# A seam with R, Q, V and H interleaved in another order, and layer tables written in single operations

## The chip, the cores and the metric

The kernel runs on one core of one Trainium2 chip. The metric is device time of one execution in microseconds (us). Its engines are TensorE (PE in the profile; PEld is its weight load), VectorE (DVE), ScalarE (ACT), GpSimd (POOL) and SyncE (SP, which only issues DMAs here). Each engine runs its own instructions in order and waits on semaphores for the others.

## What is computed

The input is 16 images of 32 x 32 pixels with 128 channels, taken as 16 x 1024 tokens. Three parts follow one another, each added to its input:

```
x = x + conv_attention(groupnorm(x))             # 8 heads of 16, windows of 64 tokens
t = t + four_layers(layernorm(t))                # the part that matters here
t = t + experts(layernorm(t))                    # 2 of 8 experts for each image

def layer(x, i):                                 # odd layers: x rolled by 32 tokens
    x = x + swin(ln1(x), ...)                    # windows of 64 tokens, 8 heads of 32
    h = ln2(x) @ W1.T + b1                       # 128 -> 256
    h = relu(depthwise_conv3(h) + bdw)
    return x + h @ W2.T + b2                     # 256 -> 128

def swin(x, ...):                                # for each window and head
    content = (q + rcb) @ k.T / sqrt(32)
    rel     = (q + rpb) @ rel_k.T                # 127 positions, rel_k = pos @ Wrel.T
    attn    = softmax(content + rel_shift(rel))
    return (attn @ v) @ Wout.T + bout
```

## The kernel before

Two images are one pair (2048 tokens in four blocks of 512); there are 8 pairs. The four layers run as 4 x 8 = 32 attentions. Between two of them lies a seam, in which the end of one pair (output projection, second norm, feed-forward) and the start of the next (transposes, Q, K, V, relative logits) are interleaved. The order of a seam is written out by hand in the string BETWEEN (L83), and every engine walks through the same list and does its own share of each job (`pe_start`, `pe_end`, `act_start`, `act_end`, `dve_start`, `dve_end`, `pool_end`). A letter is a kind of job, the digit is its block or part:

- T transposes a normalized block of the next pair; O and A are output transposes and the output projection with its residual addition; N is the second norm; X transposes its result.
- Q makes q and k of a block (two matmuls of 512 columns into banks 0 and 1, or 2 and 3); ScalarE evicts it in three operations (L849, L853, L859).
- V makes values (banks 0 to 3 in turn); ScalarE (L866) and VectorE (L1115) copy them, V0 to V5 by both engines, V6 and V7 by ScalarE alone.
- H is the first feed-forward product (bank 6 or 7), evicted by ScalarE (L943). M is the depthwise convolution: one multiply on GpSimd (L1471), two operations on VectorE (L1222, L1225). Y is the relu on ScalarE (L948). F is the second product (bank 4 or 5, L480 and L534), added to the residual xr by VectorE (L1231).
- P and p split q of channels 0 to 127 and 128 to 255 into three bf16 parts: step 0 (L1127) needs the q eviction of the fourth Q of its half; steps 1 and 3 also make ScalarE issue two DMAs each (L882); step 4 is two casts (L1149). p4 is done by VectorE in step 0 of attention.
- R makes 16 positions of relative logits for a pair of heads: 48 small matmuls (L552, 32 columns) into bank 0, evicted by ScalarE into relT (L887). There are 16 R; five lie in the seam, the others in attention at the steps of REL_AT. All use bank 0, so an R waits for the eviction of the one before it (`rel_taken`).
- B exists in the last layer only: it adds the input of the four layers (tile tt, in the room of relT0, loaded by SP after T3) to xr. ScalarE evicts R0 into relT0 only after all B are done.

An attention has steps n = 0 to 18. In each, TensorE makes the bias transposes (L588), the scores (L604), the transposes of the probabilities (L616) and the values (L629) of different blocks; VectorE finds the maximum (L1157) and subtracts it (S, L1161), then scales the outputs (L1172, L1174); ScalarE takes the exponential (L927). Into steps 6 to 9 falls VectorE's statistics of the next pair's input (L1038, L1043), into 13 to 16 its normalization (L1071) and the first output transposes (L476, bank 0).

At a layer change (three times) the attention of the last pair also makes the next layer's tables. At n = 5 TensorE multiplies positions by Wrel (`pe_relk`); at n = 6 VectorE splits the keys (`dve_rel_parts`, 5 operations) and the bias rows (`dve_row_parts`, 8) into bf16 parts; at n = 13 it writes 12 table pieces (`dve_rel_tables`, L1255 and L1262). Ahead of the seam TensorE waits for them (`R_ready`).

In the last layer the attention of pair p also prepares the expert input of pair p - 1: statistics at n = 2 to 5 (`dve_ustats`), normalization in xr at n = 7 to 10 (`dve_unorm`, L1064), sums by GpSimd (`pool_usum`, L1444 to L1448), and at n = USUM_AT = 12 two matmuls that end the sums (`pe_usum`, L712). SP stores xr and loads the next xr after that.

Of the kernel before, what the change touches and what calls it, by code (L numbers as in the profile page):

```python
# [18 lines left out]
ALU = mybir.AluOpType  # L19
# [15 lines left out]
H = 8  # L35
# [36 lines left out]
def jobs(names):  # L72
# [49 lines left out]
def build(nc, x, conv_w, conv_cols, conv_row, att_w, ffn_w, cols, rows, wrel, pos, head_mask, group_avg, eye,  # L122
# [6 lines left out]
    with ExitStack() as ctx:  # L129
# [281 lines left out]
        def pe_start(pe, it, lt, job, k, after=False):  # L411
# [19 lines left out]
            if job == "Q":  # L431
# [105 lines left out]

        def pe_rel(pe, it, lt, n):
# [96 lines left out]
        def pe_attention(pe, it, lt, following=False, next_layer=None, p=None):  # L635
# [6 lines left out]
            for n in range(NSTEP + 3):  # L642
# [241 lines left out]
        def act_rel(act, lt, n):  # L884
# [3 lines left out]
                                 ps[0][:, :].rearrange("p (t w) -> p w t", w=NW), ACT.Copy)\  # L888
# [131 lines left out]
        def dve_row_parts(dve, halves, own):  # L1020

            r, t, dst = row[:, 0:halves, :], bpart[:, 0:halves, :], brow_next[:, 0:halves, :]
            for i in range(3):
                own.made(nc.vector.tensor_copy(t, r))
                own.wait()
                own.made(nc.vector.tensor_copy(dst[DH * i:DH * (i + 1)], t[DH * i:DH * (i + 1)]))
                own.wait()
                if i < 2:
                    own.made(nc.vector.tensor_tensor(r, r, t, ALU.subtract))
                    own.wait()  # L1030
# [121 lines left out]
        def dve_attention(dve, own, it, lt, following, next_layer=None, p=None):  # L1152
            for n in range(NSTEP + 3):
# [47 lines left out]
        def dve_end(dve, own, it, lt, job, k, p=None):  # L1201
# [33 lines left out]
        def dve_rel_parts(dve, l, own):  # L1235

            dve.wait_ge(relk_taken, l + 1)
            keys = relk[:, :, 0:NPOS]
            rest = relr[:, :, 0:NPOS]
            own.made(nc.vector.tensor_copy(part[0], keys))  # L1240
            own.wait()
            own.made(nc.vector.tensor_tensor(rest, keys, part[0], ALU.subtract))
            own.wait()
            own.made(nc.vector.tensor_copy(part[1], rest))
            own.wait()
            own.made(nc.vector.tensor_tensor(rest, rest, part[1], ALU.subtract))
            own.wait()
            own.made(nc.vector.tensor_copy(part[2], rest))
            own.wait()
# [613 lines left out]
```

## Time and profile before

| what | value |
| --- | --- |
| runs | 4722.15 us median of 3 (4719.59 to 4722.88) |
| profiled execution | 4733.1 us, its span 4731.2 us |
| busy: PE, DVE, ACT, POOL | 4307.5, 3680.9, 2187.4, 1050.4 us (91%, 78%, 46%, 22%) |
| weight loads (PEld) | 3454.2 us (73%) |
| HBM | 41 GB/s over the span |
| attentions at the three layer changes | 66.48, 68.88, 68.93 us |

The profile is one execution. A line of its group table gives line, engine, operation, output and input tiles, count, busy time, mean duration of one, and the idle time of the engine just ahead with what ended it. A line of the order of time gives start, duration, engine, line, operation, tiles, shape, count and, in brackets, the idle time ahead with its releaser; the duration of a matmul includes its way through the array, so the next one starts before its end. A line by stretch gives the stretch, its length, the busy time and count of each engine, the granted clock of TensorE (1.00 is 2.4 GHz), the DMA share and GB/s; its last line is the sum and mean over all stretches asked for. The releaser named after a wait is inferred and can be another when several were waited for.

### The profile page before, as it was taken

To read this page: it belongs to the slowest core of one execution; us is meant where nothing else is said; L and a number is where in the kernel's file an instruction comes from. 1 tells how busy PE (TensorE), PEld (TensorE's weight loads), DVE (VectorE), ACT (ScalarE), POOL (GpSimd) and SP (SyncE) were. 2 spreads that over 40 slices of the span, in tenths; PEclk is the share of its full clock that TensorE was granted. 3 is DMA by queue.
4 is the path that set the end of the run, shared out by engine and by line. 5 is a ranking of instruction groups with operands and counts; after the bars stand their busy time and mean duration, and the time that the engine had idled before them with its cause. 6 is when DMAs were issued, how large, how long until landed. Compare 5 with 4: busy or idle time off the path is not lost. (4 is left out here: it accounts for less than half of the span.)

```text
span 4731.2 us, 167210 instructions
## 1 busy us (share of the span) xinstructions
PE 4307.5 (91%) x69348; PEld 3454.2 (73%) x69348; DVE 3680.9 (78%) x8729; ACT 2187.4 (46%) x3902; POOL 1050.4 (22%) x1269
## 2 busy tenths in 40 slices
PE   7999799999998999999989999999998998999687
PEld 5777577777776777777777777777777777777465
DVE  6888778777777877777777877777878888887556
ACT  3334345545544545554444545454444444444333
POOL 4444211111111111111111111111112222222455
PEclk9999799999999999999989999999999999999899
DMA  2222211111121111111211111112121222222253
GB/s 68 71 71 66 53 47 49 51 48 51 47 54 42 51 48 51 48 48 47 54 42 47 49 50 52 48 47 54 42 55 53 58 64 64 64 60 69 65 145 94
DMA packets 401316, 271.03 MB, mean 57 GB/s; under 512 B 20381, under 2 KB 382613, under 8 KB 400629
## 3 DMA queue, kind: packets, MB, share of 16 engines
q1 hardware_dynamic: 380149, 194.00, 14.6%
q10 hardware_dynamic: 20480, 67.13, 5.7%
q8 instruction: 523, 8.57, 0.8%
q14 instruction: 164, 1.34, 0.1%
HBM read 125.01 MB, written 68.94 MB: 41 GB/s over the span
## 5 line engine op out<-in xcount | busy, mean ns | idle before, releaser
L1157 DVE TENSOR_REDUCE mx<-ps 128x8 f32<-128x512 f32 x640 | 439.3, 686 | 426.8 <-PE ps L604 379.3
L552 PE MATMUL ps<-QA,RA 128*128 128x32 bf16 x8192 | 675.0, 177 | 41.4 <-ACT kE L853 25.9
L552 PEld LDWEIGHTS ps<-QA,RA 128*128 128x128 bf16 x8192 | 628.1, 96 | 93.9 <-issue 54.4
L552 PE MATMUL ps<-QC,RC 128*128 128x32 bf16 x8192 | 669.6, 176 | 3.1 <-issue 2.9
L552 PE MATMUL ps<-QA,RB 128*128 128x32 bf16 x8192 | 669.5, 176 | 3.1 <-issue 3.0
L1413 POOL TENSOR_SCALAR rstd<-mv 128x4 f32<-128x4 f32 x320 | 85.1, 266 | 2503.6 <-DVE mv L1043 2311.8
L552 PEld LDWEIGHTS ps<-QA,RB 128*128 128x128 bf16 x8192 | 628.8, 96 | 3.7 <-issue 2.0
L552 PEld LDWEIGHTS ps<-QC,RC 128*128 128x128 bf16 x8192 | 626.7, 96 | 4.5 <-issue 4.4
L927 ACT ACTIVATE PT<-ps 128x512 f32<-128x512 f32 x640 | 381.3, 596 | 490.8 <-PE ps L616 490.8
L629 PE MATMUL ps<-Vd,PT 128*64 128x66 f32 (+1 forms) x10240 | 445.1, 231 | 23.0 <-DVE osb L1174 22.1
L1161 DVE TENSOR_TENSOR S<-ps,mx 128x512 f32<-128x512 f32 x640 | 442.6, 692 | 21.9
L629 PEld LDWEIGHTS ps<-Vd,PT 128*64 128x64 f32 x10240 | 359.4, 140 | 85.9 <-issue 31.9
L616 PE MATMUL ps<-ident,S 128*128 128x128 f32 x2560 | 402.1, 281 | 9.5 <-DVE S L1161 9.5
L887 ACT ACTIVATE xT<-ps 128x512 f32<-128x512 f32 x256 | 153.0, 598 | 538.2 <-PE ps L552 538.2
L604 PE MATMUL ps<-kT,qf 32*64 32x64 f32 x16384 | 388.0, 227 | 0.6 <-issue 0.5
L604 PEld LDWEIGHTS ps<-kT,qf 32*64 32x64 f32 x16384 | 311.2, 136 | 95.2 <-issue 95.2
L1471 POOL TENSOR_SCALAR osb<-work,col 128x1024 f32<-128x1024 f32 x128 | 241.3, 1886 | 556.8 <-ACT work L943 556.8
L887 ACT ACTIVATE relT<-ps 128x512 f32<-128x512 f32 x256 | 154.5, 603 | 431.1 <-PE ps L552 418.0
L1415 POOL TENSOR_TENSOR rstd<-rstd,power 128x4 f32<-128x4 f32 x320 | 332.4, 1039 | 26.7
L522 PE MATMUL ps<-osb,w_ffn 128*128 128x512 f32 x512 | 265.8, 622 | 72.0 <-ACT work L943 71.9
L462 PE MATMUL ps<-w_att,xT 128*128 128x256 f32 (+1 forms) x1280 | 291.9, 367 | 42.7 <-DVE Vd L1115 25.7
L616 PEld LDWEIGHTS ps<-ident,S 128*128 128x128 f32 x2560 | 303.6, 144 | 30.3 <-issue 17.6
(179 smaller groups left out, 9336.1 us busy)
## 6 DMA issues: line engine op xcount, KB each, us to landing
xs<-a_scr SPq DMA_DIRECT2D x64, 512.0 KB, 4.2
xr<-a_scr SPq DMA_DIRECT2D x64, 512.0 KB, 4.3
a_scr<-xr SPq DMA_DIRECT2D x48, 512.0 KB, 3.3
t_scr<-xr SPq DMA_DIRECT2D x32, 512.0 KB, 4.0
QC<-QA ACTq DMA_DIRECT2D x64, 256.0 KB, 3.8
QA<-QA ACTq DMA_DIRECT2D x64, 256.0 KB, 3.4
QC<-kE ACTq DMA_DIRECT2D x64, 256.0 KB, 3.8
QA<-kE ACTq DMA_DIRECT2D x64, 256.0 KB, 3.7
```

What stands on the lines that cost most here:

```text
L462: last = nc.tensor.matmul(ps[k % 4][:, j * cols:(j + 1) * cols], xT[:, n * P:(n + 1) * P], w, start=True, stop=True, skip_group_check=True)
L522: nc.tensor.matmul(ps[6 + k % 2][:, :], w1[c], x2T[:, blk(b)], start=True, stop=True).then_inc(h_ready.sem, 1)
L552: last = nc.tensor.matmul(dst, r[:, hp, 2 * (WIN - 1 - t):2 * (2 * WIN - 1 - t)], q[:, hp // 2, hp % 2, t, :], start=i == 0, stop=i == 2, ...
L604: ins = nc.tensor.matmul(ps[1 + m % 3][WIN * w2:WIN * (w2 + 1), j * P + WIN * h:j * P + WIN * (h + 1)], qf[r, c, w * WIN:(w + 1) * WIN], k ...
L616: last = nc.tensor.transpose(ps[4 + n % 2][:, j * P:(j + 1) * P], S[:, n % 3, j * P:(j + 1) * P], ident[:])
L629: last = nc.tensor.matmul(ps[6 + n % 2][WIN * w2:WIN * (w2 + 1), j * P:j * P + cols], PT[:, n % 2, j * P + WIN * w2:j * P + WIN * (w2 + 1) ...
L887: nc.scalar.activation(relT[hp % 2][:, :, tb * TB:(tb + 1) * TB], ps[0][:, :].rearrange("p (t w) -> p w t", w=NW), ACT.Copy)\
L927: nc.scalar.activation(PT[:, m % 2, :], ps[4 + m % 2][:, :], ACT.Exp).then_inc(pt_taken.sem, 1)
L1157: own.made(nc.vector.tensor_reduce(mx[:, n % 2, :], bank, AX_X, ALU.max))
L1161: nc.vector.tensor_tensor(S[:, n % 3, :].rearrange("p (a s) -> p a s", s=WIN), bank, mx[:, n % 2, :].unsqueeze(2).to_broadcast([P, 8, WIN] ...
L1415: nc.gpsimd.tensor_tensor(part, part, power[:, 0:TPB], ALU.pow).then_inc(done.sem, 1)
L1471: nc.gpsimd.tensor_scalar(yT[i][c], hT[:, c, i * TOK:(i + 1) * TOK], cl(f"dw{c}1"), cl(f"bdw{c}"), ALU.mult, ALU.add).then_inc(mid_ready.s ...
```

## The change

1. The order of the seam. V4 to V7 and H4 to H7 alternate; R0 to R3 stand between and behind Q4 to Q7, and R4 ahead of p3; B0 to B3 stand ahead of P0.
2. The five R of the seam use banks 6 and 7 in turn instead of bank 0 (`rel_bank`, RELS_IN_SEAM = 5). R0 waits for the last H eviction; R2 to R4 wait for the R two before. The values of step 3, which use bank 6, wait for five R evictions.
3. Q4 waits for the V copies whose banks it needs (V4, V5 by ScalarE, and all of VectorE's); Q5 for the rest.
4. Keys and bias rows are split one operation each at steps 6 to 10; the 12 table pieces are written two at each of steps 12 to 17, and the wait for the last R moves to step 12.
5. The sums of the expert input move from step 12 to step 17 (USUM_AT), wait for the fourth output block there, and no longer hold the output transposes of step 13. SP's reload of xr waits for GpSimd's sums instead of TensorE's.
6. B waits for N of its block.

```diff
-               "P3 H2 V2 V3 H3 P4 V4 V5 H4 V6 V7 H5 M0 M1 H6 H7 Q4 Q5 Y0 Y1 Q6 M2 Q7 R0 M3 Y2 B0 B1 B2 B3 "
-               "p0 F0 R1 p1 Y3 F1 R2 p2 F2 R3 p3 F3 R4")
+BETWEEN = jobs("T0 O0 O1 T1 A0 O2 O3 T2 T3 A1 N0 A2 A3 Q0 Q1 X0 Q2 N1 Q3 X1 N2 N3 X2 B0 B1 B2 B3 P0 P1 V0 H0 P2 X3 V1 "
+               "H1 P3 H2 V2 V3 H3 P4 V4 H4 V5 H5 V6 H6 V7 H7 M0 M1 Q4 R0 Q5 Y0 R1 Q6 Y1 M2 R2 Q7 M3 Y2 R3 "
+               "p0 F0 p1 Y3 F1 p2 F2 R4 p3 F3")
...
-USUM_AT = 12
+USUM_AT = 17
...
                 if k == NB:
+                    pe.wait_ge(v_act.sem, v_act.at(it, 6))
+                    pe.wait_ge(v_dve.sem, v_dve.of(it, lt, V_DVE))
+                if k == NB + 1:
                     pe.wait_ge(v_act.sem, v_act.at(it, NW // 4))
-                    pe.wait_ge(v_dve.sem, v_dve.of(it, lt, V_DVE))
...
             if job == "R":
-                if k == 0:
-                    pe.wait_ge(q_taken.sem, q_taken.of(it, lt, CH * NB - 1))
-                if k == 1:
+                if k == 0 and after:
+                    pe.wait_ge(h_taken.sem, h_taken.at(lt - 1, CH * NB))
+                pe_rel(pe, it, lt, k)
+                if k == 4:
                     pe.wait_ge(q_taken.sem, q_taken.of(it, lt, CH * NB))
                     pe.wait_ge(k_taken.sem, k_taken.of(it, lt, CH * NB))
-                pe_rel(pe, it, lt, k)
...
+        def rel_bank(n):
+            return ps[6 + n % 2 if n < RELS_IN_SEAM else 0]
...
-            if n >= 1:
+            if n > RELS_IN_SEAM:
                 pe.wait_ge(rel_taken.sem, rel_taken.at(lt, n))
+            elif 2 <= n < RELS_IN_SEAM:
+                pe.wait_ge(rel_taken.sem, rel_taken.at(lt, n - 1))
...
                 if n == USUM_AT and p:
-                    pe.wait_ge(rel_taken.sem, rel_taken.at(lt, NSTEP))
+                    pe.wait_ge(oT_taken.sem, oT_taken.of(it, lt, NB))
                     pe_usum(pe, p - 1)
...
                     if n == 3 and lt is not None:
+                        pe.wait_ge(rel_taken.sem, rel_taken.at(lt, RELS_IN_SEAM))
...
                     if b == 0:
                         pe.wait_ge(rel_taken.sem, rel_taken.at(lt, NSTEP))
-                        if p:
-                            pe.wait_ge(usum_taken.sem, usum_taken.at(p - 1, 2))
...
                 if next_layer is not None and n == TABLES_AT + 1:
-                    dve_rel_parts(dve, next_layer, own)
-                    dve_row_parts(dve, 2, own)
-                if next_layer is not None and n == NORM_AT:
-                    dve.wait_ge(rel_ready.sem, rel_ready.at(lt, NSTEP))
-                    dve_rel_tables(dve)
+                    dve.wait_ge(relk_taken, next_layer + 1)
+                if next_layer is not None and TABLES_AT < n <= TABLES_AT + 5:
+                    dve_rel_part(own, n - TABLES_AT - 1)
+                    dve_row_part(own, 2, n - TABLES_AT - 1)
+                if next_layer is not None and TABLE_SETS_AT <= n < TABLE_SETS_AT + 6:
+                    if n == TABLE_SETS_AT:
+                        own.wait()
+                        dve.wait_ge(rel_ready.sem, rel_ready.at(lt, NSTEP))
+                    for x in range(2):
+                        dve_rel_table(2 * (n - TABLE_SETS_AT) + x)
...
                 if k == 0:
                     dve.wait_ge(tt_in.sem, tt_in.at(p, 32))
+                dve.wait_ge(xn2_ready.sem, xn2_ready.at(it, k + 1))
...
                         store_xr(u_scr, p - 1, stored_u)
-                        sp.wait_ge(usum_ready.sem, usum_ready.at(p - 1, 2))
+                        sp.wait_ge(u_added.sem, u_added.at(p - 1, 2))
```

The new functions `dve_rel_part`, `dve_row_part` and `dve_rel_table` hold one operation (for a row part of even number two) of the old loops. TABLE_SETS_AT is 12.

## Rows read from the trace of the kernel before

**Rows 1.** By stretch: 18 ordinary attentions of layers 0 to 2, their sum.

```profile
sum 974.33, PE 949.51 PEld 845.69 DVE 731.24 ACT 334.37 POOL 91.35; mean PE 52.75 PEld 46.98 DVE 40.62 ACT 18.58 POOL 5.07
```

**Rows 2.** By stretch: the 24 seams of layers 0 to 2, two and the sum.

```profile
1221.85:1283.58 61.73, 57.64 (x507) 42.22 (x505) 51.35 (x96) 39.93 (x72) 13.15 (x12) 0.97 0.14 34
1337.48:1397.51 60.03, 55.94 (x507) 41.64 (x505) 51.26 (x96) 39.78 (x72) 13.13 (x12) 1.00 0.14 35
...
sum 1486.71, PE 1380.13 PEld 1012.42 DVE 1234.32 ACT 958.29 POOL 307.59; mean PE 57.51 PEld 42.18 DVE 51.43 ACT 39.93 POOL 12.82
```

**Rows 3.** Order of time, TensorE, in one seam (V4, H4, H7, R0, F0, R1).

```profile
1017.51 1.89 PE L462 MATMUL ps<-w_att,xT 128*128 128x256 f32 x8
1019.24 1.02 PE L522 MATMUL ps<-osb,w_ffn 128*128 128x512 f32 x2
...
1026.77 1.13 PE L522 MATMUL ps<-osb,w_ffn 128*128 128x512 f32 x2 [2.32 <-ACT work L943]
...
1037.38 0.18 PE L552 MATMUL ps<-QA,RA 128*128 128x32 bf16 x1 [0.92 <-ACT kE L853]
...
1038.58 0.38 PE L480 MATMUL ps<-brow,sel 128*128 128x512 bf16 x1
...
1040.58 0.18 PE L552 MATMUL ps<-QA,RA 128*128 128x32 bf16 x1
```

**Rows 4.** By stretch: the seven attentions of the last layer but its last, first and sum.

```profile
3421.61:3479.77 58.16, 54.30 (x1447) 48.12 (x1443) 40.67 (x112) 18.57 (x32) 5.08 (x8) 0.97 0.25 67
...
sum 435.83, PE 394.38 PEld 350.21 DVE 341.67 ACT 131.43 POOL 95.15; mean PE 56.34 PEld 50.03 DVE 48.81 ACT 18.78 POOL 13.59
```

**Rows 5.** Order of time, TensorE, the sums in the second attention of that layer.

```profile
3584.16 0.35 PE L712 MATMUL ps<-ones,work 128*128 128x2 f32 x2 [2.41 <-POOL work L1448]
3587.09 0.59 PE L712 MATMUL ps<-ones,work 128*128 128x2 f32 x2 [2.57 <-POOL work L1448]
```

**Rows 6.** Order of time, ScalarE, in the seam of rows 3.

```profile
1022.28 0.69 ACT L943 ACTIVATE work<-ps,col 128x512 f32<-128x512 f32 x1
1022.86 3.15 ACT L866 ACTIVATE Vd<-ps 64x256 f32<-64x256 f32 x8
...
1033.84 2.01 ACT L948 ACTIVATE osb<-osb 128x1024 f32<-128x1024 f32 x2
1035.74 0.69 ACT L849 ACTIVATE qf<-ps,scol 128x512 f32<-128x512 f32 x1
...
1038.97 0.66 ACT L887 ACTIVATE relT<-ps 128x512 f32<-128x512 f32 x1
1039.45 1.13 ACT L948 ACTIVATE osb<-osb 128x1024 f32<-128x1024 f32 x1
...
1044.10 1.06 ACT L948 ACTIVATE osb<-osb 128x1024 f32<-128x1024 f32 x1 [1.53 <-issue]
```

**Rows 7.** Order of time, VectorE, in the same seam (P0, P4, V4 and V5).

```profile
1009.51 1.23 DVE L1127 CAST QA<-QC 128x2048 bf16<-128x2048 f32 x1 [1.62 <-ACT QC L853]
...
1021.47 3.06 DVE L1149 CAST QC<-QC 64x2048 bf16<-64x2048 f32 x2
1024.45 1.76 DVE L1115 COPY Vd<-ps 64x256 f32<-64x256 f32 x4
```

**Rows 8.** By stretch: the seven seams of the last layer, their sum.

```profile
sum 437.64, PE 400.79 PEld 295.45 DVE 375.27 ACT 279.75 POOL 90.79; mean PE 57.26 PEld 42.21 DVE 53.61 ACT 39.96 POOL 12.97
```

**Rows 9.** Order of time, VectorE: the B additions in a last-layer seam.

```profile
3651.68 2.49 DVE L1216 TENSOR_TENSOR xr<-xr,relT 128x512 f32<-128x512 f32 x4
```

**Rows 10.** Order of time, VectorE: S of step 11 in the attention of rows 5.

```profile
3584.99 0.69 DVE L1161 TENSOR_TENSOR S<-ps,mx 128x512 f32<-128x512 f32 x1
```

**Rows 11.** Order of time, VectorE: a step, tables and normalization at a layer change.

```profile
1449.01 0.68 DVE L1157 TENSOR_REDUCE mx<-ps 128x8 f32<-128x512 f32 x1
...
1450.90 0.52 DVE L1255 TENSOR_SCALAR RA<-QA,mask 128x508 bf16<-128x508 bf16 x1
...
1455.69 1.12 DVE L1071 TENSOR_SCALAR relT<-xs,mv,rstd 128x128 f32<-128x128 f32 x4
```

More of the change, by code:

```diff
@@ L95 @@
 PARTS_AT = 0
+RELS_IN_SEAM = 5
 PARTS_DONE = 4
 STATS_AT = 6
+TABLE_SETS_AT = 12
 USTATS_AT = 2
 UNORM_AT = 7
-USUM_AT = 12
+USUM_AT = 17
 TABLES_AT = 5
@@ L887, in act_rel @@
             nc.scalar.activation(relT[hp % 2][:, :, tb * TB:(tb + 1) * TB],
-                                 ps[0][:, :].rearrange("p (t w) -> p w t", w=NW), ACT.Copy)\
+                                 rel_bank(n)[:, :].rearrange("p (t w) -> p w t", w=NW), ACT.Copy)\
                 .then_inc(rel_taken.sem, 1)
@@ L1022, in dve_row_parts, with dve_row_part @@
             r, t, dst = row[:, 0:halves, :], bpart[:, 0:halves, :], brow_next[:, 0:halves, :]
-            for i in range(3):
+            for i in range(5):
+                dve_row_part(own, halves, i)
+            own.wait()
+        def dve_row_part(own, halves, i):
+            r, t, dst = row[:, 0:halves, :], bpart[:, 0:halves, :], brow_next[:, 0:halves, :]
+            own.wait()
+            if i % 2:
+                own.made(nc.vector.tensor_tensor(r, r, t, ALU.subtract))
+            else:
                 own.made(nc.vector.tensor_copy(t, r))
                 own.wait()
[L1026 to L1030, printed above, removed]
+                own.made(nc.vector.tensor_copy(dst[DH * (i // 2):DH * (i // 2 + 1)], t[DH * (i // 2):DH * (i // 2 + 1)]))
         def dve_row_set():
@@ L1184, in dve_attention @@
                 if next_layer is not None and n == TABLES_AT + 1:
-                    dve_rel_parts(dve, next_layer, own)
-                    dve_row_parts(dve, 2, own)
-                if next_layer is not None and n == NORM_AT:
-                    dve.wait_ge(rel_ready.sem, rel_ready.at(lt, NSTEP))
-                    dve_rel_tables(dve)
+                    dve.wait_ge(relk_taken, next_layer + 1)
[4 more added lines that the diff above has]
+                    if n == TABLE_SETS_AT:
+                        own.wait()
+                        dve.wait_ge(rel_ready.sem, rel_ready.at(lt, NSTEP))
+                    for x in range(2):
+                        dve_rel_table(2 * (n - TABLE_SETS_AT) + x)
                 if p and USTATS_AT <= n < USTATS_AT + NB:
@@ L1237, in dve_rel_parts, with dve_rel_part, dve_rel_table @@
             dve.wait_ge(relk_taken, l + 1)
+            for i in range(5):
+                dve_rel_part(own, i)
+            own.wait()
+        def dve_rel_part(own, i):
             keys = relk[:, :, 0:NPOS]
             rest = relr[:, :, 0:NPOS]
-            own.made(nc.vector.tensor_copy(part[0], keys))
             own.wait()
[L1242 to L1249, printed above, removed]
-        def dve_rel_tables(dve):
-            for h2 in range(2):
-                for i in range(2):
-                    nc.vector.tensor_scalar(tables[i][:, :, 0:NPOS, h2], part[i], mask[:, H + h2:H + h2 + 1], None, ALU.mult)\
-                        .then_inc(R_ready, 1)
-                for a in range(2):
-                    for half in range(2):
-                        r = slice(WIN * half, WIN * (half + 1))
-                        i = 2 if half == a else 0
-                        nc.vector.tensor_scalar(tables[2][r, a::2, 0:NPOS, h2], rp[r, i, a::2, 0:NPOS], mask[r, H + h2:H + h2 + 1],
-                                                None, ALU.mult).then_inc(R_ready, 1)
+            if i % 2:
+                own.made(nc.vector.tensor_tensor(rest, keys if i == 1 else rest, part[i // 2], ALU.subtract))
+            else:
+                own.made(nc.vector.tensor_copy(part[i // 2], keys if i == 0 else rest))
+        def dve_rel_tables(dve):
+            for n in range(12):
+                dve_rel_table(n)
+        def dve_rel_table(n):
+            h2, n = divmod(n, 6)
+            keep = mask[:, H + h2:H + h2 + 1]
+            if n < 2:
+                nc.vector.tensor_scalar(tables[n][:, :, 0:NPOS, h2], part[n], keep, None, ALU.mult).then_inc(R_ready, 1)
+            else:
+                a, half = divmod(n - 2, 2)
+                r = slice(WIN * half, WIN * (half + 1))
+                i = 2 if half == a else 0
+                nc.vector.tensor_scalar(tables[2][r, a::2, 0:NPOS, h2], rp[r, i, a::2, 0:NPOS], keep[r], None, ALU.mult)\
+                    .then_inc(R_ready, 1)
         def dve_routing(dve, own):
```

3 lines of the change are left out of this document (1 added, 2 removed).

## Prediction

> **What bounds the kernel now.** I read busy time by stretch first, cut where a seam begins (its first transpose, T0) and where attention begins (the first bias transpose, L588), then one seam in order of time, engine by engine. TensorE is the bound: in ordinary attentions it works 949.51 of 974.33 us [rows 1], 54.1 us a pair. In a seam of layers 0 to 2 it works 57.5 of 61.9 us [rows 2]. Of those 24 rows 22 show a granted clock of 0.96 or 0.97 and two 1.00. With the same waits a seam is 61.73 us with that dip and 60.03 without [rows 2]: **a dip to the lower level (1.2 of 2.4 GHz) costs 1.70 us**. Ahead of it TensorE had stood 2.32 us for ScalarE's eviction of H5 [rows 3]. The last layer's attentions are long too: 435.83 us for seven, 378.9 if they were ordinary [rows 1, 4], and in six of them TensorE stands twice at step 12 for GpSimd's sums, 2.41 and 2.57 us [rows 5].
>
> **The seam of layers 0 to 2.** I follow one seam, the times less 1000 us. Nothing changes up to the start of V4 at 17.51. TensorE's groups take, from start to start, 0.86 (V, H, half of a Q), 1.2 (R) and 2.0 (F) [rows 3].
>
> ScalarE sets the pace. A V copy costs 0.39 (eight in 3.15), an H 0.58, a Q 1.61 (two from 35.74 to 38.97), a Y 0.95, an R 0.48, and two DMA issues 1.53 [rows 6]. V4's copies begin at 20.7, four copies ahead of H4 at 22.28. In its new order V4 H4 V5 H5 V6 H6 V7 H7 it needs 12 copies and four H, 7.1 us: H7 is evicted at 27.8. H5 is evicted at 23.5 instead of 26.7, so H7 goes out behind V7 at 24.3, and the 2.32 us are gone. **What is late next:** Q4 needs VectorE's copy of V5, which ends at 26.2 behind P4's two casts [rows 7]. TensorE waits from 25.1 to 26.3. GpSimd's M2 multiply now starts at 23.5, beside the second cast instead of beside M0. The two casts took 3.06 us with a multiply beside the first; a single cast of that length takes 1.23 [rows 7]. So 0 to 0.6 us more: Q4 at 26.3 to 26.9. The Trainium skill (GPSIMD Engine Reference, section 1, "Specifications") says that GpSimd and VectorE share SBUF interfaces and contend when VectorE runs a two-port mode or has two SBUF inputs; by that Q4 would start at 26.9, inside these bounds.
>
> From there TensorE runs Q4 R0 Q5 R1 Q6 R2 Q7 R3 F0 F1: 8 x 0.86 + 4 x 1.2 + 2 x 2.0 = 15.7 us, to 42.0 or 42.6. R0's new wait for H7's eviction (27.9) has Q5 and all later matmuls behind it; Q4's issue ends at 28.0, so it costs nothing, and 0.6 if ScalarE is late by that. Banks 6 and 7 in turn end the chain of R, eviction, R: R2 finds R0 evicted some 4 us earlier. R4 still waits for Q7's evictions, now done. ScalarE from 27.8: Q4 R0 Q5 Y0 R1 Q6 Y1 R2 Q7 Y2 R3, p1's DMA issues, Y3: 4 x 1.61 + 4 x 0.48 + 4 x 0.95 + 1.53 = 13.7 us, and up to 1.1 where it waits for R0 or Q5: 41.5 to 42.6. F2 needs Y3, so the two engines arrive together. F2 R4 F3 are 5.2 us: attention starts at **47.2 to 47.8 instead of 51.70, 3.9 to 4.5 us earlier**, 1.70 of it the dip. VectorE keeps its order; its last addition ends near 50.2 and attention needs it at 51 for the first maximum: 0.8 us of cover, and what exceeds that delays step 0. The values of step 3 now wait for five R evictions, which ended 10 us earlier: 0.
>
> I take 3.8 for the 22 dipped seams and 2.1 for the two others: **88 us**. Upper bound 4.5 and 2.8: 105. Lower bound: every eviction counted with its full time to the result and the dip kept, 1.3 a seam: 31. Whether the dip goes decides most of that. Its wait of 2.32 us becomes one of 1.0 to 1.6 and two under 0.5. Two seams with the old wait had no dip, so a shorter one should seldom bring it.
>
> **The last layer's seam.** Seven take 437.64 us, 62.5 each [rows 8]. Today four B additions (2.49 us [rows 9]) stand ahead of p0 and hold back R0's eviction. Moved ahead of P0 they fall into a wait of 1.62 us [rows 7]; P0 and all behind it, on VectorE and at P3 on ScalarE, slip by 0.8. Their new wait for N, on their own engine, ended before. SP issues the tile's load after T3, long before; if it were late it would hold VectorE's whole queue (P, V, M) by what it is late. In the last pair VectorE idles at that place. New seam: 60.03 less 2.2 to 2.8, plus 0.8: mean 58.4. I add 0.4 for a longer wait of Q4 that may bring a dip: 3.7 each, **26 us** (10 to 33).
>
> **The last layer's attention.** Moved from step 12 to 17, the sums no longer stop TensorE for 4.98 us, nor bring dips. The first pair has no sums and takes 58.16 us [rows 4]; the six others average 62.95. VectorE, with the statistics and normalization of the expert input in these pairs, may take the wait's place: it ends step 11's S at 3585.7 [rows 10], 1.5 us after TensorE could use it, and from there a step of 1.9 and four of 2.9 with a normalization [rows 11] bring T0 to 3599.6, 57.6 us after the start. At step 17 TensorE waits some 0.8 us for the fourth output block's eviction and spends 0.6 on the sums, inside that. I take 58.2: 4.8 x 6 = 29, and 1 in the last pair. **30 us** (20 to 45). SP reloads xr when GpSimd has added, earlier than now; nobody waits for that load: 0.
>
> **Tables and rows.** Thirteen small operations are spread over steps 6 to 10 and twelve table writes over 12 to 17. They are not fewer: the tables alone are 4.79 us in a row [rows 11]. VectorE works through from step 6 on, and a step with statistics or a normalization already costs it 2.9 [rows 11], as much as TensorE's. So the one stall becomes several smaller ones. TensorE waits for all tables ahead of T0, and the last two now end in step 17: 0 to 2 us. Dips may go, 1.7 each. **0 us**, -6 to +8 for the three layer changes. The keys' product and its eviction stay.
>
> **Start and end.** Ahead of the first attention five R no longer wait for one another; in the last pair F2 no longer waits for B. At 0.6 to 1.2 us each, **5 us** (2 to 9).
>
> **Sum:** 88 + 26 + 30 + 0 + 5 = 149. The profiled execution (span 4731.2, time 4733.1) would come to 4584; the median of the runs is 4722.15, 11 lower, and from it the forecast is **4573**.
>
> **Rivals.**
> 1. *The clock still falls once in each seam.* For: a wait of over 1 us stays. Against: two seams with the longer one escaped. 24 x 2.1 + 7 x 2.0 + (30 - 6 x 1.7) + 3 = 87: **4635**. 22%.
> 2. *ScalarE becomes the bound.* Three R evictions more and p1's DMA issues stand ahead of Y3. If each costs its whole time to the result, F2 waits 1.3 us; with the dip kept the gain is 1.3 a seam: 31 + 7 + 20 + 3 = 61, **4661**. For: the two engines meet within 0.1 us in my sum. Against: ScalarE works only 958.29 of 1486.71 us in these seams [rows 2]. 10%.
> 3. *The sums' move does not do what the change says*, VectorE's lag taking nearly all of the wait's place: 149 - 25 = 124, **4598**. 5%.
> 4. *Slower: the clock stays down through the seam.* From V4 to F3, TensorE would run short R matmuls (32 columns) and single V and H groups, each after a brief wait for a bank. If that keeps it at the lower level, each us of work there costs one more. A seam has to lose 4.8 us (149 / 31) before it is slower than now, which is that much of its 28 us of work. With a quarter, 7 us, it is 31 x 2.2 = 68 more: **4790**. For: a dip follows a wait today. Against: the same short matmuls fill attention, where TensorE works 97% [rows 1], and undisturbed seams have three such waits at 1.00 [rows 2]. 4%.
>    The Trainium skill (TensorE: Matmul & The Clock Gate, section "A second HAM failure mode: psum-queue depth-cycling") tells of a kernel in which brief idling between groups of matmuls, as the banks are cycled, makes the clock swing between its levels; by that rule this rival would be the likeliest, 4790. The trace has the brief waits without the swing [rows 2].
> 5. *No measurable change*, if 2 and a worse table part join with late loads: 4%.
>
> **How the numbers follow.** Forecast 55%, its own range 4545 to 4610. To leave out no more than 2 in 10 the range takes in 1 and half of 2, and at the low end the upper bounds of the first two terms: **4540 to 4655**. Faster by over 0.2% holds the forecast and rivals 1 to 3, 0.92; within 0.2% (9 us, about what a measurement can tell from no change) 0.04; slower 0.04.
>
> **What would show it.** Right: no wait of H7 for ScalarE; Q4 waiting about 1 us for VectorE's copy L1115; R between the Q, with no wait for relT; seams near 58 us at 1.00; last-layer attentions near 58 with no wait for GpSimd at step 12; table attentions as long as now, with two or three small waits for S. Wrong: seams above 60 or at 0.97 (rival 1), F2 waiting over 1 us for ScalarE's L948 (rival 2), VectorE waiting for a DMA ahead of B, TensorE waiting over 2 us for a table at T0.

## The result, and the profile after

The changed kernel takes 4597.8 us (median of 4 runs, 4584.53 to 4601.05), the kernel before beside it 4722.47: a ratio of 0.9732, interval 0.9713 to 0.9751. That is 125 us less where 149 were forecast. The profiled execution has a span of 4599.1 us, 132.1 less than before; the two profiled executions took 10.6 and 3.3 us more than their medians.

The head of the page:

```profile
span 4599.1 us, 167282 instructions
PE 4273.2 (93%) x69348; PEld 3433.5 (75%) x69348; DVE 3653.0 (79%) x8729; ACT 2172.0 (47%) x3902; POOL 1062.2 (23%) x1269
q8 instruction: 523, 8.57, 0.8%
```

By stretch, cut as in [rows 1, 2, 4, 8]: two ordinary attentions and the sum of 18; a seam, a seam behind a layer change and the sum of 24; two attentions of the last layer and the sum of seven; the sum of its seven seams; the sum of the three table attentions.

```profile
922.04:975.90 53.86, 52.58 (x1443) 46.89 (x1441) 43.07 (x112) 17.97 (x31) 5.07 (x8) 1.00 0.26 73
2064.67:2120.41 55.74, 52.89 (x1442) 46.92 (x1440) 43.05 (x112) 17.97 (x31) 5.07 (x8) 1.00 0.27 71
sum 983.67, PE 951.78 PEld 846.33 DVE 774.97 ACT 323.43 POOL 91.20; mean PE 52.88 PEld 47.02 DVE 43.05 ACT 17.97 POOL 5.07
...
975.90:1033.87 57.97, 56.28 (x508) 41.64 (x506) 48.08 (x95) 39.92 (x73) 13.26 (x12) 1.00 0.12 29
1438.33:1500.29 61.96, 58.24 (x504) 43.49 (x505) 49.67 (x92) 40.25 (x73) 13.27 (x12) 0.97 0.14 35
sum 1400.82, PE 1356.73 PEld 1004.65 DVE 1156.95 ACT 959.28 POOL 317.43; mean PE 56.53 PEld 41.86 DVE 48.21 ACT 39.97 POOL 13.23
...
3344.43:3399.44 55.01, 52.92 (x1442) 46.92 (x1440) 43.10 (x113) 17.96 (x31) 5.07 (x8) 1.00 0.29 79
3575.15:3635.79 60.64, 56.52 (x1447) 49.99 (x1445) 53.41 (x162) 18.31 (x33) 15.01 (x22) 0.94 0.29 81
sum 411.19, PE 387.68 PEld 342.96 DVE 364.18 ACT 127.82 POOL 95.12; mean PE 55.38 PEld 48.99 DVE 52.03 ACT 18.26 POOL 13.59
...
sum 410.41, PE 394.96 PEld 291.33 DVE 347.86 ACT 279.49 POOL 93.38; mean PE 56.42 PEld 41.62 DVE 49.69 ACT 39.93 POOL 13.34
...
sum 207.60, PE 176.38 PEld 154.71 DVE 156.88 ACT 56.33 POOL 15.93; mean PE 58.79 PEld 51.57 DVE 52.29 ACT 18.78 POOL 5.31
```

A seam of layers 0 to 2 is 57.97 us where it was 61.73 with a dip, and its clock is 1.00: all 21 seams that don't follow a layer change lie between 57.91 and 58.04. But the ordinary attentions have become **longer**, 983.67 us against 974.33 [rows 1], and VectorE works 43.05 us in each instead of 40.62: it finishes work of the seam there.

The span divides like this (before less after; an attention ends where T0 starts, so the wait ahead of T0 is in it):

| part | forecast | measured |
| --- | --- | --- |
| 24 seams of layers 0 to 2 | 88 | 1486.71 - 1400.82 = 85.9 |
| 7 seams of the last layer | 26 | 437.64 - 410.41 = 27.2 |
| 7 attentions of the last layer | 30 | 435.83 - 411.19 = 24.6 |
| 3 table attentions | 0 | 204.29 - 207.60 = -3.3 |
| start (with the first attention) and end | 5 | 4.4 + 3.0 = 7.4 |
| 18 ordinary attentions | 0 | 974.33 - 983.67 = -9.3 |
| 2 first attentions of layers 1 and 2 | 0 | -0.4 |
| sum | 149 | 132.1 |

TensorE in order of time: V7, H7 and Q4 in the seam that stands above (its T0 is at 975.90), two stalls in the ordinary attention that stands above, and two waits in the last layer's attention that begins at 3458.08:

```profile
1009.85 1.03 PE L466 MATMUL ps<-w_att,xT 128*128 128x256 f32 x4
1010.71 1.02 PE L526 MATMUL ps<-osb,w_ffn 128*128 128x512 f32 x2
1012.59 1.12 PE L449 MATMUL ps<-xT,w_att 128*128 128x512 f32 x2 [0.86 <-DVE Vd L1129]
...
2073.36 0.44 PE L625 MATMUL ps<-ident,S 128*128 128x128 f32 x2 [0.67 <-issue]
2078.64 0.19 PE L561 MATMUL ps<-QA,RB 128*128 128x32 bf16 x1 [1.01 <-issue]
...
3502.38 0.66 PE L597 MATMUL ps<-ident,xT 128*128 128x128 f32 x4 [1.78 <-DVE S L1175]
3514.16 0.61 PE L720 MATMUL ps<-ones,work 128*128 128x2 f32 x4 [0.69 <-ACT work L903]
```

H7 (1010.71) starts without a wait; Q4 (L449) waits 0.86 us for VectorE's copy of V5 and starts 36.7 us after T0, the earlier of the two starts that were forecast. What the forecast didn't have are the two stalls of attention with no releaser ("issue"), in the middle of rows of matmuls whose operands had long been there. Counting such waits over 0.25 us, the 18 ordinary attentions have 13 with 8.72 us; before they had 3 with 1.19.

### The profile page after: what moved, and what is told of

It reads as the page before. It is cut to its first block, busy times and chain, and to the rows that moved or that the text cites. A ratio compares the mean times of both kernels' runs of the same rounds, so it can differ in the third digit from the quotient of the medians.

```text
span 4599.1 us, 167282 instructions
## 1 busy us (share of the span) xinstructions
PE 4273.2 (93%) x69348; PEld 3433.5 (75%) x69348; DVE 3653.0 (79%) x8729; ACT 2172.0 (47%) x3902; POOL 1062.2 (23%) x1269
## 3 DMA queue, kind: packets, MB, share of 16 engines
q8 instruction: 523, 8.57, 0.8%
## 4 chain that ended last, share of the span: by engine, by line
PE 64%; DVE 20%; ACT 6%; issue 6%; DMA 2%; SPq 2%; POOL 1%; ACTq 1%; DVEq 0%; POOLq 0%
PE ps L561 12%; PE ps L638 6%; PE ps L613 6%; PE ps L625 5%; PE ps L506 5%; PE ps L597 5%; PE ps L538 5%; PE ps L449 4%; PE ps L577 3%; PE ps L454 3%; PE ps L480 2%; DVE QC L1163 2%; DVE Vd L1129 2%; PE ps L763 2%; PE ps L425 2%
## 5 line engine op out<-in xcount | busy, mean ns | idle before, releaser
L1497 POOL TENSOR_SCALAR osb<-work,col 128x1024 f32<-128x1024 f32 x128 | 253.9, 1984 | 522.8 <-ACT work L951 522.8
L449 PE MATMUL ps<-xT,w_att 128*128 128x512 f32 x576 | 308.2, 617 | 30.9 <-DVE Vd L1129 20.8
L466 PEld LDWEIGHTS ps<-w_att,xT 128*128 128x128 f32 x1280 | 222.2, 191 | 134.0 <-issue 89.8
```

The source lines that it names most:

```text
L449: nc.tensor.matmul(ps[2 * (k % 2)][:, :], wqc if lt is None else wq[c], xT[:, blk(b)], start=True, stop=True).then_inc(q_ready.sem, 1)
L466: last = nc.tensor.matmul(ps[k % 4][:, j * cols:(j + 1) * cols], xT[:, n * P:(n + 1) * P], w, start=True, stop=True, skip_group_check=True)
L1497: nc.gpsimd.tensor_scalar(yT[i][c], hT[:, c, i * TOK:(i + 1) * TOK], cl(f"dw{c}1"), cl(f"bdw{c}"), ALU.mult, ALU.add).then_inc(mid_ready.s ...
```

## Experiments: what the seam's gain is made of

Ratios are against the kernel before in the same comparison; the changed kernel's is 0.9732.

**V and H in their old order (u_vh).**

```diff
-"... P4 V4 H4 V5 H5 V6 H6 V7 H7 M0 M1 Q4 R0 ..."
+"... P4 V4 V5 H4 V6 V7 H5 M0 M1 H6 H7 Q4 R0 ..."
```

> The changed kernel with V and H in their old order (V4 V5 H4 V6 V7 H5 M0 M1 H6 H7), all else as changed. Theory 1, the order of V and H is what removes the dip: H7 waits some 2.3 us for the eviction of H5 again, Q4's wait of 0.87 us goes, and the dip of 1.70 us is back in most seams. 31 x (2.3 - 0.87 + 1.70) = 97 us slower, about 4695; seams near 61 us at a granted clock of 0.97. Theory 2, the dip came from the R groups at the end of the old seam with their brief waits: the wait of H7 is back but the clock stays at 1.00, 31 x 1.4 = 44 us slower, about 4642, seams near 59.4.

0.9868 (0.9851 to 0.9885). Two seams and the sum of 24, by stretch:

```profile
639.57:698.71 59.14, 56.05 (x508) 41.69 (x505) 48.90 (x94) 40.16 (x73) 13.16 (x12) 1.00 0.11 28
753.78:814.68 60.90, 57.73 (x508) 42.21 (x505) 49.01 (x95) 40.26 (x73) 12.79 (x12) 0.97 0.11 27
sum 1450.05, PE 1370.51 PEld 1012.69 DVE 1176.43 ACT 965.72 POOL 311.39; mean PE 57.10 PEld 42.20 DVE 49.02 ACT 40.24 POOL 12.97
```

H7's wait of 2.3 us is back in every seam, Q4's is gone, and the dip comes in 12 of the 21 seams away from a layer change (before: 19). It lies between the two expectations: 1.2 us a seam by the wait, and 1.7 more wherever the dip comes. The order of V and H is the largest part of the gain, and it works twice: it takes away a wait and, in most seams, the dip behind it.

**R and F in their old order (u_rtail).**

```diff
-"... M0 M1 Q4 R0 Q5 Y0 R1 Q6 Y1 M2 R2 Q7 M3 Y2 R3 p0 F0 p1 Y3 F1 p2 F2 R4 p3 F3"
+"... M0 M1 Q4 Q5 Y0 Y1 Q6 M2 Q7 R0 M3 Y2 p0 F0 R1 p1 Y3 F1 R2 p2 F2 R3 p3 F3 R4"
```

> The changed kernel with the R products and F back in their old order (Q4 Q5 Y0 Y1 Q6 M2 Q7 R0 M3 Y2 p0 F0 R1 p1 Y3 F1 R2 p2 F2 R3 p3 F3 R4), the new banks kept. Theory 1 (order of V and H decides): only R0's wait of 0.9 us and a little of the evictions come back, 0.6 to 1 us a seam, 19 to 31 us slower, 4617 to 4629, seams near 58.8 at 1.00. Theory 2 (the R groups at the end bring the dip): 2.3 to 2.7 us a seam, 71 to 84 us slower, 4669 to 4682, clock 0.97 in the seams.

0.9687 (0.9670 to 0.9703): **faster** than the changed kernel, where both theories had it slower. A seam, and the sums of 18 ordinary attentions and of the seven of the last layer:

```profile
861.99:919.74 57.75, 56.05 (x508) 41.76 (x505) 50.16 (x96) 39.54 (x72) 13.28 (x12) 1.00 0.15 36
...
sum 973.44, PE 949.06 PEld 845.36 DVE 733.39 ACT 334.18 POOL 91.19; mean PE 52.73 PEld 46.96 DVE 40.74 ACT 18.57 POOL 5.07
...
sum 402.84, PE 381.09 PEld 337.75 DVE 345.44 ACT 132.01 POOL 95.10; mean PE 54.44 PEld 48.25 DVE 49.35 ACT 18.86 POOL 13.59
```

The seams are not longer with R at the end (57.75), and the ordinary attentions are back at 973.44. (The seven of the last layer take 401.1 to 411.2 us in the traces of the runs that keep GpSimd's sums as in the changed kernel and at step 17, so 402.84 shows nothing by itself.) VectorE tells why: 50.16 us in the seam and 40.74 in attention, against 48.08 and 43.05. Step p0 and the first addition behind F, VectorE in order of time, in the changed kernel (the seam from 975.90) and then here:

```profile
1024.24 1.23 DVE L1141 CAST kE<-kE 128x2048 bf16<-128x2048 f32 x1 [0.94 <-ACT kE L861]
1026.87 0.69 DVE L1251 TENSOR_TENSOR xr<-ps,xr 128x512 f32<-128x512 f32 x1 [1.39 <-PE ps L538]
```

```profile
2051.45 1.22 DVE L1141 CAST kE<-kE 128x2048 bf16<-128x2048 f32 x1
2052.70 0.69 DVE L1251 TENSOR_TENSOR xr<-ps,xr 128x512 f32<-128x512 f32 x1
```

With R among the Q, the last q eviction and F0 come later. VectorE waits for both, its last addition ends 2.58 us after the start of attention instead of 0.22 (means of 21 seams), and 2.3 us of its work fall into attention, with the transfers behind them. The first of a pair's stores and the next loads, SyncE's queue in order of time, in the changed kernel, where this attention starts at 2064.67, and then here, where it starts at 2061.86:

```profile
2067.46 0.40 SPq L1684 DMA_DIRECT2D a_scr<-xr  x1
2073.10 3.63 SPq L1606 DMA_DIRECT2D xs<-a_scr  x2
```

```profile
2062.48 0.40 SPq L1684 DMA_DIRECT2D a_scr<-xr  x1
2068.91 4.35 SPq L1606 DMA_DIRECT2D xs<-a_scr  x2
```

The stores begin 2.8 us after the start of attention instead of 0.6. The first load follows them and the second waits for step 4 in both kernels, so stores and loads lie closer together in the changed one: its two loads go out within 3.63 us, here within 4.35. On the mean of the 18 attentions the second load follows the first by 2.2 us in the changed kernel and by 4.3 here (4.5 before).

**Loads of the next input two steps later (xs_late).**

```diff
-        XS_AT = (2, 4)
+        XS_AT = (4, 6)
```

> The changed kernel with the two loads of the next pair's input issued after steps 4 and 6 of attention instead of 2 and 4, nothing else. Theory 1: TensorE's stalls with no releaser in ordinary attentions (8.72 us in 18 pairs, where the kernel before has 1.19) come from its instruction fetches, which meet the stores and these loads, now issued closer together because attention starts earlier against them. Then the stalls fall to 1 to 3 us, the 18 attentions from 983.7 to some 975, and the kernel is 6 to 9 us faster, about 4590. Theory 2: the stalls have another cause (the order of the instructions itself): the sum stays within 2 us of 983.7. Should the loads be late for the statistics at step 6, VectorE waits for a DMA there and attention grows.

0.9685 (0.9656 to 0.9714); this interval and that of the changed kernel just touch. The sum of the 18 ordinary attentions:

```profile
sum 973.31, PE 948.71 PEld 844.83 DVE 774.78 ACT 323.61 POOL 91.36; mean PE 52.71 PEld 46.93 DVE 43.04 ACT 17.98 POOL 5.08
```

The profiled span is 9.9 us shorter than that of the changed kernel. The attentions fall by 10.4 us to the old sum, the stalls from 8.72 to 1.82 us, while VectorE's share stays at 43.04: it was the transfers, not VectorE, that stopped TensorE. The seven traces with R among the Q and the loads at steps 2 and 4 have 981.3 to 988.8 us and 5.80 to 12.89 us of stalls, so the fall is more than the spread between runs. The instruction queue of the page moves 8.57 MB in 523 packets, 16.4 KB each, during the run. The traces tie the stalls to it: each of the 13, and each of the five left here, ends 1.2 to 1.5 us after the end of a packet of this queue, of which an attention has 11 or 12. The packets ahead of the 13 stalls took no longer than the others (median 1.09 against 1.12 us), so if they were late, they had started late. That TensorE's stalls are late packets of this queue is the reading that fits; no run takes the fetches away, and what held the packets back is not shown. The Trainium skill (Advanced Engine Details and Errata, section "ISA Cache") gives cache lines of 16 KB, each of 256 instructions; the size of these packets agrees.

**R4 behind F3 (r4_last).**

```diff
-"p0 F0 p1 Y3 F1 p2 F2 R4 p3 F3"
+"p0 F0 p1 Y3 F1 p2 F2 p3 F3 R4"
```

> The changed kernel with R4 behind F3 instead of ahead of it, one place in the order. Theory 1 (transfers against attention): the last addition, the stores and the loads behind them come 1.2 us, the time of R4, earlier against the start of attention; the 18 ordinary attentions fall from 983.7 to between 974 and 980 and the kernel is 4 to 10 us faster, 4588 to 4594. Theory 2 (only the R groups among the Q, ahead of F0, do it): no change, within 2 us.

0.9734 (0.9704 to 0.9764), the 18 attentions 983.34: no change. The stores didn't move, 2.70 us after the start of attention on average against 2.77, since VectorE's additions and not F3 on TensorE set their time. The premise of theory 1 failed, so this run doesn't speak against the transfers; it agrees with theory 2, that the R ahead of F0 set VectorE's end.

**Old order of R with one bank (one_bank)**, on top of u_rtail and pool_late (below): R in bank 0 with its old waits.

```diff
-RELS_IN_SEAM = 5
+RELS_IN_SEAM = 0
...
-                if k == 0 and after:
-                    pe.wait_ge(h_taken.sem, h_taken.at(lt - 1, CH * NB))
-                pe_rel(pe, it, lt, k)
-                if k == 4:
+                if k == 0:
+                    pe.wait_ge(q_taken.sem, q_taken.of(it, lt, CH * NB - 1))
+                if k == 1:
...
+                pe_rel(pe, it, lt, k)
...
-            if n > RELS_IN_SEAM:
+            if n >= 1:
...
```

> best_a with all R products in bank 0 again, as in the kernel before, so that of the change to R nothing is left. Theory 1: the separate banks are worth R0's wait for the eviction of Q6, 0.9 us a seam, as before: 31 x 0.9 = 28 us slower than best_a, about 4591, seams near 58.6. Theory 2: F0 to F2 wait for ScalarE in either case (with Q4 0.87 us earlier F2 waited 0.77), so R0's wait is covered: within 5 us of best_a, below 4569, seams near 57.8, and the change to R has no part in the gain.

0.9707 (0.9685 to 0.9728) against 0.9650 for best_a, the same kernel with the new banks. TensorE's waits in a seam:

```profile
PE ps L559 <- ACT kE L858: 1.2, 1, 1.2
PE ps L449 <- DVE Vd L1126: 0.9, 1, 0.9
```

R0 waits 1.2 us again, and the 21 seams away from a layer change are 1238.9 instead of 1217.3 us, all at 1.00. The banks are worth about 1 us a seam; the interleaving of R among Q is what costs.

**P4 behind M1 (best_p4)**, on top of best_a.

```diff
-"... H3 P4 V4 H4 V5 H5 V6 H6 V7 H7 M0 M1 Q4 ..."
+"... H3 V4 H4 V5 H5 V6 H6 V7 H7 M0 M1 P4 Q4 ..."
```

> best_a with P4 (VectorE's two casts) behind M1 instead of ahead of V4. Theory 1: Q4's wait of 0.87 us for VectorE's copy of V5 goes and nothing takes its place: 31 x 0.87 = 27 us faster than best_a, about 4533, seams near 56.9. Theory 2: ScalarE works without a break from V2 to the end of the Q evictions, so that Q4 starts earlier but Q6, Q7 or F0 wait for ScalarE by as much: under 5 us, seams near 57.6. Theory 3: the casts come too late for R0 (q3 placed): TensorE waits at R0 and the seam grows.

0.9663 (0.9650 to 0.9676), not faster than best_a (0.9650, 0.9637 to 0.9664). Waits in a seam:

```profile
PE ps L484 <- ACT osb L956: 0.8, 1, 0.8
PE ps L466 <- ACT kT L867: 0.3, 1, 0.3
```

Q4 no longer waits, and F waits 0.8 us for ScalarE's relu (L956) instead. From V to F the seam is ScalarE's, as the forecast had it where its two engines "arrive together"; Q4's wait is covered.

## Experiments: sums and tables

**The sums at step 12 again (u_sums).**

```diff
-USUM_AT = 17
+USUM_AT = 12
...
-                    pe.wait_ge(oT_taken.sem, oT_taken.of(it, lt, NB))
+                    pe.wait_ge(rel_taken.sem, rel_taken.at(lt, NSTEP))
...
```

> The changed kernel with the sums of GpSimd taken at step 12 again. Theory 1: the waits of 2.41 and 2.57 us at step 12 and their dips come back, six attentions of 62.9 instead of 59.4 us: 21 us slower, about 4619. Theory 2, VectorE's lag beside GpSimd's sums is the larger part and stays either way: under 8 us slower, below 4606.

0.9795 (0.9774 to 0.9815). In the third attention of the last layer TensorE waits for GpSimd as in [rows 5]:

```profile
PE ps L722 <- POOL work L1476: 4.8, 2, 2.4
```

Six attentions take 372.8 us instead of 356.2 (345.3 to 356.2 in the traces of the seven runs with GpSimd's sums as in the changed kernel and at step 17), theory 1. The sums' move does what it says, and rival 3 is out.

**GpSimd's sums behind the last normalization (pool_late).**

```diff
-                pool.wait_ge(u_ready.sem, u_ready.at(p, 2 * i + 2))
+                pool.wait_ge(u_ready.sem, u_ready.at(p, NB))
```

> The changed kernel with GpSimd's two sums both waiting for the last normalization of the expert input; today the first sum starts after the second one. Theory 1: VectorE's last normalization of the group (0.34 us each alone, 1.08, 0.89 and 0.62 beside GpSimd's first sum) makes the S of step 11 late, TensorE waits 1.78 us for it and the clock dips after that. Then the wait falls to 0.1 us and most dips go: six attentions of 54.5 to 56 instead of 59.4 us, 20 to 29 us faster, 4569 to 4578. Theory 2: the dips have another cause, the wait alone goes: 10 us, about 4588. Theory 3: the sums come too late for step 17: TensorE waits there for GpSimd and nothing is gained.

0.9676 (0.9647 to 0.9705). The last normalization (L1078) and GpSimd's first sum (L1470) in order of time, in the changed kernel and then here, where an attention and the sum of seven follow:

```profile
3498.32 2.68 DVE L1078 TENSOR_SCALAR xr<-xr,umv,urstd 128x128 f32<-128x128 f32 x4
...
3498.05 1.27 POOL L1470 TENSOR_TENSOR work<-xr 128x512 f32<-128x512 f32 x1
```

```profile
3503.26 1.11 DVE L1078 TENSOR_SCALAR xr<-xr,umv,urstd 128x128 f32<-128x128 f32 x4
...
3504.45 1.27 POOL L1470 TENSOR_TENSOR work<-xr 128x512 f32<-128x512 f32 x1 [1.43 <-DVE xr L1078]
...
3463.75:3518.35 54.60, 53.30 (x1446) 47.27 (x1444) 50.89 (x160) 18.31 (x33) 15.03 (x22) 1.00 0.32 90
sum 386.09, PE 373.27 PEld 330.81 DVE 348.96 ACT 127.87 POOL 95.27; mean PE 53.32 PEld 47.26 DVE 49.85 ACT 18.27 POOL 13.61
```

Four normalizations take 1.11 us alone and 2.68 beside GpSimd. With that gone S of step 11 is in time, TensorE's 1.78 us of waiting fall to 0.2, and none of the six attentions has a dip: 25.1 us less in the seven, theory 1. (Against the 401.1 us of the fastest trace with the sums beside the normalization it is 15.) Over the traces with the sums at step 17, a clock below 1.00 is in 30 of 42 such attentions where this wait is 1.76 to 2.13 us (seven runs) and in 1 of 30 where it is 0.19 to 0.56 (the five runs with this edit). The long normalization stood in the kernel before too, VectorE in order of time:

```profile
3581.68 2.67 DVE L1064 TENSOR_SCALAR xr<-xr,umv,urstd 128x128 f32<-128x128 f32 x4
```

The Trainium skill (GPSIMD Engine Reference, section 1, "Specifications") has GpSimd and VectorE contend where VectorE runs a two-port mode. The Trainium skill also says that single-source f32 work from SBUF to SBUF can run in such a mode (VectorE: DVE Perf Modes, section "Mode 2×_2P"). The 2.68 against 1.11 agree.

**Tables and rows in two blocks again (u_tables).**

```diff
...
-                    dve_rel_part(own, n - TABLES_AT - 1)
-                    dve_row_part(own, 2, n - TABLES_AT - 1)
...
-                    for x in range(2):
-                        dve_rel_table(2 * (n - TABLE_SETS_AT) + x)
+                    dve_rel_parts(dve, next_layer, own)
+                    dve_row_parts(dve, 2, own)
+                if next_layer is not None and n == NORM_AT:
...
+                    dve_rel_tables(dve)
```

> The changed kernel with keys, rows and tables made in two blocks again (step 6, step 13). Theory 1, VectorE is short of time from step 6 on and the spreading only moved the stall to the end of attention: the new waits at T0 (2.01, 1.84, 1.84 us) and the longer table attentions (1.4, 0.5 and 1.4 us) go, 9 us faster, about 4589. Theory 2, the table attentions are longer because the weights arrive later (2.46 us of waiting at the keys' product): the tables' own time stays the same in sum, within 3 us of the changed kernel. Theory 3, spreading does gain: 6 us slower, 4604.

0.9727 (0.9711 to 0.9743): in time no change, as theory 2 has it. TensorE's waits in the second of these attentions:

```profile
PE ps L711 <- DMA w_att<-in_att_w: 4.0, 1, 4.0
PE ps L625 <- DVE S L1175: 3.3, 1, 3.3
PE ps L597 <- DVE S L1175: 1.7, 1, 1.7
PE ps L638 <- DVE osb L1188: 0.7, 1, 0.7
```

The two blocks cost 3.3 + 1.7 + 0.7 = 5.7 us of waiting for VectorE; spread, the same pair waits 2.2 + 0.9 + 1.7 for S and the outputs and 1.8 at T0, 6.6. So the stall was cut up, moved to the end and made 0.9 longer, as theory 1 has it. With the seams behind them the three table attentions take 387.5 us here and 391.1 in the changed kernel, although the weights come later here (4.0 us of waiting against 2.3). What the tables gain the ordinary attentions lose in this trace, 988.8 us against 983.7, but the edit doesn't touch those: their stalls differ between runs (20 with 12.89 us here).

**Table writes by ScalarE (act_tables):** the twelve writes become activations with the mask as scale, three in each of steps 13 to 16.

```diff
+                if next_layer is not None and 13 <= n < 13 + 4:
+                    for x in range(3):
+                        act_rel_table(3 * (n - 13) + x)
...
+                nc.scalar.activation(tables[n][:, :, 0:NPOS, h2], rp[:, n, :, 0:NPOS], ACT.Copy, scale=keep).then_inc(R_ready, 1)
...
-                    for x in range(2):
-                        dve_rel_table(2 * (n - TABLE_SETS_AT) + x)
```

> The changed kernel with the twelve table writes moved from VectorE (steps 12 to 17) to ScalarE (steps 13 to 16, three each). Theory 1: in the last pair of a layer VectorE is the bound from step 6 to the end, with or without the spreading, by its sum of work; 4.8 us less of it takes away the wait at T0 (2.01, 1.84, 1.84 us) and those of the last three steps (0.44, 1.79, 1.70), 17 us for three layers, and 5 to 10 us of dips: 4571 to 4581. Theory 2: ScalarE's writes hold back the exponentials and the output evictions by as much: within 5 us of the changed kernel.

0.9691 (0.9663 to 0.9719). Table attentions and the seams behind them fall from 391.1 to 383.4, 7.7 us instead of 17 to 27. The waits in the first one:

```profile
PE ps L711 <- DMA w_att<-in_att_w: 4.1, 1, 4.1
PE ps L638 <- ACT PT L935: 4.0, 3, 2.2
```

T0 no longer waits, but the values wait 4.0 us for exponentials that stand behind ScalarE's writes, and the weights come late again. Both theories hold in part.

**Both gains together (best_a):** u_rtail and pool_late.

> The changed kernel with two edits that each made it faster alone: the old order of R and F, and GpSimd's sums behind the last normalization. Theory 1: the two have nothing to do with each other, so their gains add up: 4577.5 with the order alone, and the six attentions of the last layer from 348.8 to 331 us: about 4560, clock 1.00 in those six. Theory 2: part of the order's gain was already that fewer dips fell into the last layer (348.8 against 356.2): then the sums gain less than 10 us, about 4568.

0.9650 (0.9637 to 0.9664); the six attentions take 334.5 us, one of them (58.6 us) with a dip. They fall by 14.3 us from u_rtail's 348.8, where theory 1 had 18 and theory 2 under 10: the gains add up in the main. The two gains measured alone would have given 0.9631.

**The tables' waits (best_tab),** on top of best_a.

```diff
-                    if next_layer is not None:
-                        pe.wait_ge(R_ready, (l + 2) * NR)
                     for job, k in between:
+                        if next_layer is not None and (job, k) == ("R", 0):
+                            pe.wait_ge(R_ready, (l + 2) * NR)
...
-                    sp.wait_ge(stored_a, pairs * 32 + lt * 96)
...
                     load_start(l + 1)
+                    sp.wait_ge(stored_a, pairs * 32 + lt * 96)
```

> best_a with TensorE's wait for the tables ahead of R0 instead of ahead of T0 and the next layer's loads issued ahead of SyncE's wait for the stores. Theory 1: T0's wait (1.84 to 2.01 us in three pairs) goes, and 1 us or more of the waiting at the keys' product, with it one dip in two: 9 to 15 us faster than best_a, about 4548. Theory 2: VectorE is the bound to the end of these pairs, so what T0 no longer waits for is waited for at the output transposes or the first additions behind it: under 4 us.

0.9626 (0.9613 to 0.9639), the fastest, 1.1% below the changed kernel. Waits in the second table attention, and the sum of the three by stretch:

```profile
PE ps L625 <- DVE S L1175: 2.2, 2, 1.8
PE ps L638 <- DVE osb L1188: 1.7, 1, 1.7
PE ps L597 <- DVE S L1175: 0.9, 2, 0.6
PE ps L711 <- issue: 0.2, 1, 0.2
```

```profile
sum 187.53, PE 168.51 PEld 147.89 DVE 144.10 ACT 58.15 POOL 15.96; mean PE 56.17 PEld 49.30 DVE 48.03 ACT 19.38 POOL 5.32
```

The waits for VectorE stay. The three attentions fall from 202.0 us (best_a) to 187.5, with TensorE's idle time from 27.7 to 19.0 and its busy time from 174.3 to 168.5: 5.5 are the wait ahead of T0 (three times 1.84), 3.2 the rest of the waiting, that for the weights, and 5.8 the dips that followed. The seams behind them stay as they were, 186.5 and 185.9, so what no longer waits ahead of T0 is not waited for later; theory 1, at the upper end of its 9 to 15 us in these rows (15.0). The runs with the old order of R and TensorE's old wait at T0 have 195.5 to 202.7 us in these attentions, best_a at the long end, so the 5.5 us of T0's wait are shown and the rest is less certain.

## Why the prediction was right or wrong

- **Seams of layers 0 to 2: right in time.** The wait of H7 and the dip went, Q4's wait came as named and at the time named; 85.9 us against 88. The 0 to 0.6 us more for GpSimd's multiply beside P4's second cast were 0: the two casts took 1.80 and 1.22 us, as before, and the multiply, which started after the cast, took 1.86 instead of 1.19. But R among Q was counted as part of the gain, and u_rtail shows that it is none.
- **The step that failed:** "its last addition ends near 50.2 and attention needs it at 51 for the first maximum: 0.8 us of cover". The time was right (the addition ends 2.6 us after the start of attention, and the stores follow), but only VectorE's own next use was set against it. SyncE's stores and loads hang on the same addition, and p3's DMAs, too, go out 2.1 us later against the start of attention. Ordinary attentions, forecast unchanged, lost 9.3 us to the stores and loads (xs_late, u_rtail); what part p3's DMAs have in that was not tested.
- **Last layer's seams: right**, 27.2 against 26, with no dip.
- **Last layer's attentions: the direction right, the rest in the wrong place.** Forecast 58.2 us, measured 59.4 in six and 55.0 in the first. The forecast saw S of step 11 come 1.5 us late, but carried that lag on to T0 as the sum of VectorE's work. TensorE waits for it at step 12 (1.78 us), GpSimd's sum beside the last normalization is what makes it late, and it brings dips that the forecast had left out (pool_late). The working has a slip as well: a step of 1.9 and four of 2.9 from 3585.7 end at 3599.2, not 3599.6, some 2 us in six attentions.
- **Tables: 0 was a little too good.** -3.3 us in the table attentions, inside -6 to +8. The stall was cut up as described, but spreading made it some 1 us a layer longer (u_tables), and T0's wait, forecast as 0 to 2, took the whole 1.84 to 2.01. In sum TensorE stood 7.7 us longer, in part for the weights of the keys' product, and worked 4.4 us less.
- **Rivals.** The clock doesn't fall in the seams (1) nor stay down (4). By the Trainium skill's rule that the prediction cites for rival 4 (TensorE: Matmul & The Clock Gate, section "A second HAM failure mode: psum-queue depth-cycling"), brief idling between groups should have made the clock swing; 21 seams at 1.00 with four or five waits of 0.13 to 0.87 us each show no swing. The measured 4597.8 is rival 3's 4598, but by luck: the sums' move worked (u_sums), and what is missing lies mostly in the ordinary attentions, the tables and the dips of the last layer. ScalarE as the bound (2) has no price in the changed kernel, where F2 doesn't wait; best_p4 shows that it caps what more could be gained.

## What to carry to other kernels

When a stretch of the bound engine is made shorter, look at what the slower engines still finish behind its end, and at every transfer that hangs on that work: it can move into the next stretch (here 2.3 us of VectorE's 50) and take transfers along. Between two edits that come as one, undo each alone; here one part of the reordering paid and the other cost. A wait should stand ahead of the job that needs it, not ahead of the list, and a load behind only the waits that guard its own data.

## What the runs showed of the hardware

- TensorE stood up to 1.35 us with no releaser inside rows of ready matmuls when the two loads went out 2.2 us apart right behind the stores; 13 times in 18 attentions, 5 times with the loads two steps later. Each of these stalls ended 1.2 to 1.5 us after a packet of the instruction queue.
- VectorE's f32 normalization took 2.4 times as long (2.68 against 1.11 us) beside a GpSimd addition, which kept its 1.27 us. In P4, the cast that started after GpSimd's multiply took 1.80 us and the one that started ahead of it 1.22; the multiply took 1.19 and 1.86.
- A single wait of 2.3 us was followed by a drop of TensorE's clock to 1.2 GHz in 12 of 21 seams (u_vh) and 19 of 21 (before), one of 1.2 us (one_bank) in none of 21. In the last layer's attentions a wait of about 1.8 us was followed by one in 30 of 42.
